# Products with the adapters' A for two tiles in one visit of TensorE

## What was changed

The eight products with A become a function, `lora_h`. It is called for both tiles of a pair in the even tile, behind the first half (eight products) of `xs_lo` x `w_hi`, so behind the 24th product of the tile; the odd tile has none. The visit waits for x1 and A of the odd tile as well. ScalarE gathers A of the next tile ahead of the split of its x1. SyncE's reload of `xt` waits for `xs_lo` too.

```diff
--- before.py
+++ after.py
@@ -400,6 +400,7 @@
                     sp.wait_ge(b_ready, t + 1)
                     load_ab(t + 2, u)
                     sp.wait_ge(h_ready, t + 1)
+                    sp.wait_ge(xs_lo_ready, t + 1)
                     load_xt(t + 2, u)
                 for half in range(2):
                     sp.wait_ge(out_taken, t * 2 + 4 + half + 1)
@@ -572,27 +573,33 @@
             pe.wait_ge(bias_ready, 2)
             pe.wait_ge(ones_made, 2)
 
-            def tile(t, u):
-                acc = psU[:, 4 * u:4 * u + 4, :].rearrange("p a f -> p (a f)")
-                halves = (slice(0, 512), slice(512, 1024))
-
-                pe.wait_ge(xs_hi_ready, t + 1)
-                pe.wait_ge(out_taken, t * 2 + 2)
-                for cols in halves:
-                    for c in range(ND):
-                        pe.matmul(acc[:, cols], xs_hi[u][:, c, :], w_hi[:, c, cols], start=(c == 0), stop=False)
-
-                pe.wait_ge(xs_lo_ready, t + 1)
-                pe.wait_ge(a_ready, t + 1)
+            def lora_h(u):
                 for c in range(ND):
                     k = c % CG
                     mm = pe.matmul(psY[32 * k:32 * k + 2 * R, u, 0:P], a_f[u][:, c, :],
                                    xt[u][:, c, :, :].rearrange("p b h -> p (b h)"),
                                    start=(c < CG), stop=(c >= ND - CG))
                 mm.then_inc(h_ready, 1)
+
+            def tile(t, u):
+                acc = psU[:, 4 * u:4 * u + 4, :].rearrange("p a f -> p (a f)")
+                halves = (slice(0, 512), slice(512, 1024))
+
+                pe.wait_ge(xs_hi_ready, t + 1)
+                pe.wait_ge(out_taken, t * 2 + 2)
                 for cols in halves:
                     for c in range(ND):
+                        pe.matmul(acc[:, cols], xs_hi[u][:, c, :], w_hi[:, c, cols], start=(c == 0), stop=False)
+
+                pe.wait_ge(xs_lo_ready, t + 1)
+                for half, cols in enumerate(halves):
+                    for c in range(ND):
                         pe.matmul(acc[:, cols], xs_lo[u][:, c, :], w_hi[:, c, cols], start=False, stop=False)
+                    if half == 0 and u == 0:
+                        pe.wait_ge(a_ready, t + 2)
+                        pe.wait_ge(x1_ready, t + 1)
+                        lora_h(0)
+                        lora_h(1)
                 pe.wait_ge(w_lo_ready, NG)
                 for half, cols in enumerate(halves):
                     for c in range(ND):
@@ -825,8 +832,8 @@
             with act.Fori(0, NT // 2 - 1) as i:
                 for u in range(2):
                     t = i * 2 + u
+                    gather_a(t + 1, 1 - u, i + u)
                     split_x(t + 1, 1 - u)
-                    gather_a(t + 1, 1 - u, i + u)
                     take(t, u, i)
             split_x(NT - 1, 1)
             gather_a(NT - 1, 1, NT // 2 - 1)
```

More of the change, by code:

```diff
@@ L573, in _ @@
             pe.wait_ge(ones_made, 2)
+            def lora_h(u):
+                for c in range(ND):
+                    k = c % CG
+                    mm = pe.matmul(psY[32 * k:32 * k + 2 * R, u, 0:P], a_f[u][:, c, :],
+                                   xt[u][:, c, :, :].rearrange("p b h -> p (b h)"),
+                                   start=(c < CG), stop=(c >= ND - CG))
+                mm.then_inc(h_ready, 1)
             def tile(t, u):
```

## What the kernel has to compute

```python
# x: (32, 64, 1024); every batch is a (64 x 1024) matrix, 64 channels, 1024 positions
x = x + _L0_cond_ref(x, ...)        # state-space convolution along the positions, masked by length
# second stage, on x1 = the sum above:
base_out = jnp.einsum('bti,oi->bto', x, W) + b        # W: 1024 x 1024
A = lora_As[adapter_mapping]                          # per batch: 1024 x 16
Bm = lora_Bs[adapter_mapping]                         # per batch: 16 x 1024
lora_h = jnp.einsum('bti,bir->btr', x, A)
lora_out = jnp.einsum('btr,bro->bto', lora_h, Bm)
x = x + (base_out + lora_out * SCALING)
```

## Where the time went without the edit

| | us |
|---|---|
| median of 3 runs | 345.46 (343.61 to 345.66) |
| the profiled execution's own time | 343.49 |
| its span in the trace | 341.7 |
| PE busy | 321.3 (94%) |
| DVE busy | 265.1 (78%) |
| ACT busy | 130.9 (38%) |
| products with A (L589), share of the chain that ended last | 3% |

### Its profile

One profiled execution on the slowest core, in us unless ns is written; L12 is line 12 of the kernel. 1 busy time (PEld: TensorE's weight loads), 2 busy tenths in 40 slices (PEclk: granted clock), 3 DMA queues, 4 the chain that ended last, 5 costly groups with the idle time before them and its releaser, 6 DMA issues.

```text
span 341.7 us, 5465 instructions
## 1 busy us (share of the span) xinstructions
PE 321.3 (94%) x1866; PEld 267.8 (78%) x1866; DVE 265.1 (78%) x439; ACT 130.9 (38%) x237; POOL 4.7 (1%) x18
## 2 busy tenths in 40 slices
PE   0698999999999989799999999999999999999996
PEld 0576999999999979587787787777778778778774
DVE  6998799799999987798687678669669669668620
ACT  5989749955333377121321230220231131122101
POOL 0400000000000000000000000000000000000000
PEclk9999999999999999999999999999999999999999
DMA  7901995059816543033233332422323322332011
GB/s 236 414 18 36 337 298 200 0 135 408 282 74 225 175 145 103 8 119 120 92 123 92 103 116 89 145 85 99 131 77 107 123 90 94 123 100 114 1 61 61
DMA packets 23595, 45.81 MB, mean 134 GB/s; under 512 B 2764, under 2 KB 13468, under 8 KB 22174
## 3 DMA queue, kind: packets, MB, share of 16 engines
q1 hardware_dynamic: 23362, 45.37, 39.5%
q10 hardware_dynamic: 220, 0.28, 0.2%
HBM read 37.15 MB, written 8.50 MB: 134 GB/s over the span
## 4 chain that ended last, share of the span: by engine, by line
PE 81%; DVE 13%; ACT 2%; issue 1%; DMA 1%; DVEq 0%; ACTq 0%
PE psU L595 18%; PE psU L583 18%; PE psU L599 17%; PE psY L489 7%; PE psU L446 5%; PE psY L519 3%; PE psV L432 3%; PE psY L589 3%; PE psY L524 3%; PE psU L603 2%; DVE st L920 1%; DVE sx L918 1%; DVE sa L915 1%; DVE sx L917 1%; DVE st L923 1%
## 5 line engine op out<-in xcount | busy, mean ns | idle before, releaser
L805 ACT ACTIVATE res<-psU 128x512 f32<-128x512 f32 x32 | 19.2, 598 | 136.6 <-PE psU L603 136.6
L599 PE MATMUL psU<-w_lo,xs_hi 128*128 128x512 f32 x256 | 64.8, 395 | 0.0
L583 PE MATMUL psU<-w_hi,xs_hi 128*128 128x512 f32 x256 | 62.5, 395 | 2.0 <-ACT xs_hi L823 2.0
L595 PE MATMUL psU<-w_hi,xs_lo 128*128 128x512 f32 x256 | 64.0, 402 | 0.0
L583 PEld LDWEIGHTS psU<-w_hi,xs_hi 128*128 128x128 f32 x256 | 47.9, 187 | 13.8 <-issue 2.3
L595 PEld LDWEIGHTS psU<-w_hi,xs_lo 128*128 128x128 f32 x256 | 46.9, 188 | 13.3 <-issue 3.2
L599 PEld LDWEIGHTS psU<-w_lo,xs_hi 128*128 128x128 f32 x256 | 48.2, 188 | 11.5
L1167 DVE COPY h_sum<-psY 32x128 f32<-32x128 f32 x16 | 4.5, 280 | 43.5 <-PE psY L589 43.4
L489 PE MATMUL psY<-x,window 128*128 128x256 f32 (+7 forms) x256 | 37.7, 307 | 0.0
L489 PEld LDWEIGHTS psY<-x,window 128*128 128x128 f32 x256 | 36.4, 191 | 1.6 <-issue 0.8
L1136 DVE TENSOR_TENSOR zt<-x,mask 128x1024 f32 (+1 forms) x15 | 30.0, 1998 | 0.5
(11 more groups left out here) (140 smaller groups left out, 368.8 us busy)
## 6 DMA issues: line engine op xcount, KB each, us to landing
x<-xT SPq DMA_DIRECT2D x8, 1024.0 KB, 9.5
window<-kdir SPq DMA_DIRECT2D x16, 512.0 KB, 5.3
xt<-xB SPq DMA_DIRECT2D x16, 512.0 KB, 3.5
out<-res SPq DMA_DIRECT2D x32, 256.0 KB, 2.0
toep<-kpad SPq DMA_DIRECT2D x6, 512.0 KB, 8.2
w_raw<-wT SPq DMA_DIRECT2D x1, 2048.0 KB, 16.5
w_raw<-wT SPq DMA_DIRECT2D x2, 1024.0 KB, 4.7
a_raw<-loraA SPq DMA_DIRECT2D x32, 64.0 KB, 1.8
```

The source lines that it names most:

```text
L583: pe.matmul(acc[:, cols], xs_hi[u][:, c, :], w_hi[:, c, cols], start=(c == 0), stop=False)
L595: pe.matmul(acc[:, cols], xs_lo[u][:, c, :], w_hi[:, c, cols], start=False, stop=False)
L599: pe.matmul(acc[:, cols], xs_hi[u][:, c, :], w_lo[:, c, cols], start=False, stop=False)
L805: act.activation(res[u][:, 512 * half:512 * half + 512], psU[:, 4 * u + 2 * half:4 * u + 2 * half + 2, :].rearrange("p a f -> p (a f)"), A ...
```

## Forecast, written ahead of the run

The prediction took TensorE's products to bound the second stage. From 345.46 us it took 2.4 us for eight pairs and added 1.3 us for the first pair's wait: 344.4 us, range 342.3 to 346.3.

## On the chip

The kernel needs nearly the same time, 0.44% less.

| | before | after |
|---|---|---|
| median of 16 runs each, us | 343.69 (343.38 to 345.79) | 342.51 (342.28 to 343.57) |
| span of the profiled execution, us | 341.7 | 340.5 |
| PE busy, us | 321.3 | 319.4 |

The ratio of after to before is 0.9956, with a 95% interval of 0.994 to 0.9972: 1.5 us less, by the interval 1.0 to 2.1 us. The two medians differ by 1.18 us. The gain is small and clear of noise.

What follows compares the result with a forecast made beforehand.

Steps and rivals of the forecast that it cites:

- The saving of a pair: In the second stage, a joint visit saves 0.30 us a pair (0.20 to 0.37), 2.4 us over eight pairs.
- The wait in the first pair: Ahead of the first joint visit, TensorE stands about 1.3 us, once, until x1 of tile 1 is complete.
- No wait in later pairs: In later pairs x1 is made in or before the even tile's first microsecond, so TensorE has no such wait.
- 1.8 us to spare ahead of the product that reads h: Stacking h takes 2.4 us, against about 4.2 us behind the joint visit's first half before the product reading h.
- The forecast's way to slower: Late stacking of h delays x1, so all eight pairs wait 1.3 us: 353.5 us; slower by over 1% had chance 0.07.
- The later reload of x1's buffer: In the even tile the reload comes some 2 us later and still lands in time.
- the base of the sum: The time of the whole kernel before, taken as 345.46 us, to which the saving and the wait were applied.

## Afterwards

### Why the prediction was wrong, and where it was right

The main cause of the measured gain: each time TensorE turns from the full-width products to the small products with A and back (a visit), it pays a fixed price of 0.33 us beside 0.44 us for each set of eight, and the change halves the visits, 16 to 8. A pair of tiles fell from 24.87 to 24.55 us, which in seven pairs gives 2.2 us, and a wait in the first pair takes 1.1 of them back. With both sets in the even tile but apart, a pair took 24.89 us; with four visits it took 25.54 us, three times 0.33 us above 24.55; with a third set in the joint visit 24.99 us.

Where the idle time of a visit comes from was seen when the products were turned so that they used all 128 columns: the loader's idle 0.37 us ahead of the visit and 0.20 us behind it went, while the types stayed f32 amid fp32r. So these idle times come with the strips of 32 columns, not with the type; how much of the 0.33 us they make, and whether narrow loads or the place in the array cause them, is not shown. The Trainium skill, page "TensorEngine Tiling (Array Packing)", section "Tiling Modes", says that changing the tiling mode drains TensorE; by that rule the price hangs on the number of visits, and the traces agree with that, at 0.33 us for each.

**The saving of a pair** was forecast at 0.30 us (0.20 to 0.37), from the loader's idle time, and measured 0.32 us. The number is right, but partly by luck. The forecast looked at the visit alone, and there the second set cost 1.01 - 0.58 = 0.43 us and not the 0.38 us of its loads, so the visits gave 0.15 us, less than the 0.20 us that the forecast had as its least. The other 0.17 us came from the products ahead of and behind a visit, which take 0.10 and 0.09 us more for it and were left out.

**The wait in the first pair** was forecast at 1.3 us, once, as TensorE stands until x1 of tile 1 is made: right, 1.31 us in the trace. With x1 of tile 1 made ahead of the stacking of B it was gone, and the full-clock runs fell from 342.42 to 341.03 us.

**No wait in later pairs, and 1.8 us to spare ahead of the product that reads h**: right. No later wait of TensorE stands in the trace. The product started 1.8 us after h was stacked; its weight load, which reads h, started 1.5 us after it. The forecast's way to slower, a wait in all eight pairs and 353.5 us, did not occur. The later reload of x1's buffer made nobody wait either, as forecast: no wait for it stands among the waits of the second stage.

**The gather of A ahead of the split** had no term in the forecast, and its 1.3 us held only because the gather was there: with it put back behind the split TensorE waited 2.68 us for 1.31 in the first pair, and the kernel took 344.05 us.

**The step that failed is the base of the sum.** The forecast subtracted 1.1 us from 345.46 us and gave 344.4 us. That is 0.7 us above 343.69 us, what the kernel before takes by 16 runs, so against it the forecast says slower, while the change made the kernel 1.5 us faster (1.0 to 2.1), clear of noise, at 342.51 us. 345.46 us was the median of three runs, 343.61, 345.46 and 345.66, two of them from an upper group. Of 16 runs of the kernel before, 12 lie between 343.38 and 343.85 and 4 between 345.39 and 345.79. The profiled execution, 343.49 us, stood beside the median and belonged to the lower group; the trace at full clock, from which every term was read, described that group and no other. The right base for those terms was 343.6, and 343.6 - 1.1 = 342.5 us.

**A term was missing as well.** In the executions of the upper group that have a trace, TensorE's granted clock is at half for some 3 us at the start of tile 0, and the first 16 products take 5.37 us for 3.84. With two sets or more in the joint visit that dip delays the visit until x1 of tile 1 is ready, so the dip and the wait are not paid both: with a third set in the visit, a trace with the dip has no wait, and the visit starts 0.15 us later behind the start of tile 0 than in the changed kernel's trace at full clock. The groups agree: in the lower group, at full clock, the median fell from 343.59 to 342.42 us, 1.17 us, which is the sum of the trace; in the upper group from 345.56 to 343.07 us, 2.49 us, more by 1.32, the length of the wait. The estimate of 1.5 us over all runs lies between the two. With x1 of tile 1 first there is no wait to hide the dip behind, and the five dipped runs were at 343.14 us, no faster than 343.07, while the full-clock ones gained 1.4 us. The dip was seen in the traces of three other forms of the changed kernel; no upper run of the kernels before and after has a trace, and they are put to it by their times and, where listed, by their mean clock of 0.995. The dip is also not the whole of the upper group: it costs 1.5 us in those traces, where the groups of the kernel before lie 2.0 us apart, and in two of the three tile 0 started 0.8 and 1.0 us late, for a reason that stays open.

### What to carry to other kernels

Where small products in strips stand among full-width ones on a bound TensorE, count the visits, not only the products, and read the price of a visit from start to start, with the groups on either side. When work for two tiles is joined, the first pair is the one to check: the second tile's operands must be there earlier than they used to be, and the order of the other engines in the prologue decides (another 1.4 us at full clock here). Before a change of under 1% is forecast, look whether the runs of before fall into groups and which of them the trace belongs to, and compare group with group: a median between two groups moves with their shares.

### What the runs showed of the hardware

Behind an idle time of 1.96 or 1.97 us of TensorE, the same in all eight traces, its granted clock stayed at 1.00 in some executions and went to half (0.50 from 142 to 144 us with x1 of tile 1 made first) for some 3 us in others, with a mean of 0.995 over the run; 16 products then took 5.37 us for 3.84. The Trainium skill, page "TensorE: Matmul & The Clock Gate", section "Part 1: The HAM clock gate", gives 1.2 and 2.4 GHz as the two states; the stretch at 0.50 agrees. With the gather behind the split, the wait of 2.68 us was followed by the fall, and not the one of 1.96 us before it. Stretches of that trace:

```profile
139.40:143.00 3.60, 3.53 (x15) 2.89 (x16) 3.53 (x4) 0.00 (x0) 0.00 (x0) 1.00 0.00 0
143.00:145.30 2.30, 2.30 (x11) 1.52 (x9) 2.17 (x3) 0.00 (x0) 0.00 (x0) 1.00 0.07 22
145.30:148.00 2.70, 0.04 (x1) 0.00 (x0) 1.21 (x1) 1.36 (x2) 0.00 (x0) 1.00 0.32 85
148.00:150.00 2.00, 1.99 (x33) 1.60 (x34) 1.01 (x4) 0.00 (x0) 0.00 (x0) 0.59 0.00 0
150.00:152.00 2.00, 2.00 (x6) 1.57 (x6) 1.87 (x6) 0.00 (x0) 0.00 (x0) 0.56 0.74 262
```

No idle time is needed either. With the products with A turned to full width, the clock fell in two later pairs in or right behind a joint visit, while TensorE had not waited since the first pair (0.57 from 180 to 184 us), and each fall cost 28.47 - 26.91 = 1.56 us. What decides in which executions the clock falls behind the 1.96 us was not tried and stays open.
